# Thirteen idle products ahead of two transposes, and five pairs of them in the first cross attention's steps, on eight cores

## The diff under test

The products ahead of step P6 of units 0 and 1 become 13 where they were 1. The first half's cross attention of the fourth layer (j = 0) gets two products at each of its steps 0, 1, 2, 5 and 6, into bank 3; its step 4, where n is 11, gets none.

```diff
             if u < 2 and p < NP + NJ:
-                keep_warm(pe, (1, 1)[u], bank=7)
+                keep_warm(pe, 13 if p == NP else 1, bank=7)
...
             if j == 3:
                 keep_warm(pe, n, bank=0)
+            elif j == 0 and n < 11:
+                keep_warm(pe, 2, bank=3)
```

## The program it belongs to

```python
# six times: local attention over windows of 32 tokens, 16 heads of 64
qkv = x @ Wqkv; q, k, v = jnp.split(qkv, 3, -1)
q = l2norm(q) * qs; k = l2norm(k) * ksc
q = q * cos * scale + rotate_half(q) * sin * scale
k = k * cos * inv + rotate_half(k) * sin * inv
out = local_attention(q, k, v); x = out @ Wo + x
x = ffn_layer(shift_tokens(x), ...) + x
# then, with k = v = ctx (77 rows) and q = layernorm(x)
scores = jnp.einsum('bqd,bkd->bqk', qp, kp) * scale
probs = jax.nn.softmax(scores, axis=-1)
ctx = jnp.einsum('bqk,bkd->bqd', probs, vp)
x = x + jnp.einsum('bqd,ed->bqe', ctx, Wo) + bo
```

## The kernel as it stood

| what | value |
|---|---|
| time, median of 3 runs (range) | 801.21 us (799.6 to 803.77) |
| the profiled execution's own time | 802.39 us |
| span of its slowest core, core 2 | 800.6 us |
| spans of the other cores | 791.9 to 799.4 us |
| PE busy | 748.7 us, 94% of the span |
| DVE, ACT, POOL busy | 67%, 63%, 47% |
| the chain that ended last | PE 71%, DVE 17%, ACT 4%, issue 4%, POOL 2% |

### One profiled run, no edit

One profiled execution on the slowest core, in us unless ns is written; L12 is line 12 of the kernel. 1 busy time (PEld: TensorE's weight loads), 2 busy tenths in 40 slices (PEclk: granted clock), 3 DMA queues, 4 the chain that ended last, 5 costly groups with the idle time before them and its releaser, 6 DMA issues.

```text
span 800.6 us, 16995 instructions; the slowest of 8 cores (791.9 to 800.6 us)
## 1 busy us (share of the span) xinstructions
PE 748.7 (94%) x6607; PEld 529.3 (66%) x6608; DVE 533.2 (67%) x960; ACT 502.0 (63%) x891; POOL 373.1 (47%) x429
## 2 busy tenths in 40 slices
PE   8999898699999999999999999998989999899998
PEld 6764495566665766576567656665767888756677
DVE  3869555578769778976997598769771643347322
ACT  2654413477778877786778688778764675435353
POOL 3044304678477856866675778478731100000000
PEclk9999989889999999999999999999997999999999
DMA  7600000113023202321222222112152000400000
GB/s 205 193 2 0 1 2 0 27 34 104 18 54 98 82 4 78 94 61 44 68 64 61 54 61 61 61 53 55 27 175 106 1 1 28 184 1 1 1 1 7
DMA packets 21547, 43.44 MB, mean 54 GB/s; under 512 B 7677, under 2 KB 10972, under 8 KB 20060
## 3 DMA queue, kind: packets, MB, share of 16 engines
q1 hardware_dynamic: 21468, 42.36, 18.1%
HBM read 31.21 MB, written 0.13 MB: 39 GB/s over the span
## 4 chain that ended last, share of the span: by engine, by line
PE 71%; DVE 17%; ACT 4%; issue 4%; POOL 2%; DMA 0%; SPq 0%; DVEq 0%; POOLq 0%; ACTq 0%
PE PS L1083 11%; PE PS L1061 6%; PE PS L1044 6%; PE PS L1100 5%; PE PS L1573 5%; PE PS L1584 5%; PE PS L160 5%; PE PS L1089 4%; PE PS L1035 3%; DVE ARENA L1248 3%; PE PS L117 2%; DVE ARENA L1213 2%; DVE ARENA L1209 2%; DVE ARENA L1251 2%; DVE ARENA L603 2%
## 5 line engine op out<-in xcount | busy, mean ns | idle before, releaser
L1328 POOL TENSOR_TENSOR ARENA<-ARENA 128x256 f32<-128x256 f32 x192 | 135.5, 729 | 43.5 <-DVE ARENA L1248 43.1
L1083 PE MATMUL PS<-WQKV,Y 128*128 128x512 f32 x288 | 144.4, 606 | 0.7 <-DVE ARENA L1248 0.7
L1248 DVE TENSOR_TENSOR ARENA<-PS,ARENA 128x1024 f32<-128x1024 f32 x96 | 116.6, 1214 | 22.2 <-ACT ARENA L1173 21.0
L144 POOL TENSOR_TENSOR LN_R<-LN_S,NHALF 128x2 f32<-128x2 f32 (+1 forms) x32 | 21.6, 683 | 225.9 <-DVE LN_S L139 225.9
L1306 POOL TENSOR_TENSOR ARENA<-ARENA 128x768 f32<-128x768 f32 x48 | 70.0, 1472 | 71.9 <-DVE ARENA L1218 71.9
L1335 POOL TENSOR_TENSOR ARENA<-ARENA 128x512 f32<-128x512 f32 x96 | 97.2, 1044 | 9.7 <-ACT ARENA L1166 8.6
L1136 ACT ACTIVATE ARENA<-PS 128x512 f32<-128x512 f32 x96 | 57.3, 597 | 38.4 <-PE PS L1044 38.0
L1044 PEld LDWEIGHTS PS<-IDF,ARENA 128*128 128x128 f32 x384 | 42.1, 142 | 49.8 <-POOL ARENA L1306 23.6
L1173 ACT ACTIVATE ARENA<-PS 128x512 f32<-128x512 f32 x96 | 56.5, 599 | 26.4 <-PE PS L1083 23.8
L1187 ACT ACTIVATE ARENA<-PS 128x512 f32<-128x512 f32 x96 | 53.4, 604 | 23.4 <-PE PS L1089 23.3
L1044 PE MATMUL PS<-IDF,ARENA 128*128 128x128 f32 x384 | 61.6, 284 | 5.4 <-POOL ARENA L1306 4.5
(11 more groups left out here) (343 smaller groups left out, 1466.5 us busy)
## 6 DMA issues: line engine op xcount, KB each, us to landing
WQKV<-L1F_qkv SPq DMA_DIRECT2D x12, 768.0 KB, 4.7
MOEW<-MOEW SPq DMA_DIRECT2D x36, 256.0 KB, 3.3
MOEW<-L2F_w SPq DMA_DIRECT2D x4, 1024.0 KB, 7.3
MOEW<-L3F_w SPq DMA_DIRECT2D x4, 1024.0 KB, 6.0
WO<-L1F_wo SPq DMA_DIRECT2D x6, 512.0 KB
W<-L1F_w SPq DMA_DIRECT2D x6, 341.0 KB
MOEW<-MOEW SPq DMA_DIRECT2D x12, 128.0 KB, 3.2
MOEW<-L0F_g SPq DMA_DIRECT2D x1, 1024.0 KB, 6.8
```

The source lines that it names most:

```text
L1083: pe.matmul(PS[:, proj_bank(u, p), :], tokens(i % NS)[:, t * P:(t + 1) * P], W_QKV[:, g, q, :], start=True, stop=True).then_inc(p_proj, 1)
L1248: dve.tensor_tensor(L_T12[p % 2].rearrange("p k (h d) -> p k h d", h=8), raw, both, ALU.mult).then_inc(p_t12, 1)
L1328: ins = pool.tensor_tensor(qk[:, :, v, :], t1[:, :, v, :], t2[:, :, 1 - v, :], ALU.add)
```

## A guess before measuring

TensorE was taken to bound the kernel, its clock low in the touched stretches. Core 2: 800.6 - 6.5 + 1.2 = 795.3 us; core 4: 799.4 - 3.5 + 1.2 = 797.1 us; forecast 796.5 us, within 791 to 802 us.

## Measured

The edit saved 0.68% of the run time.

| | before | after |
|---|---|---|
| time, median of 9 runs (range) | 802.77 us (798.84 to 806.9) | 796.49 us (794.05 to 798.58) |
| ratio, 95% interval | | 0.9932 (0.9913 to 0.9951) |
| span of the slowest core in the profile | 800.6 us (core 2) | 793.6 us (core 1) |
| spans of the other cores | 791.9 to 799.4 us | 788.1 to 793.1 us |

A forecast was written before the change was run, and what follows sets the result against it.

The forecast's parts named there:

- Twelve more products of 0.23 us fit into 3.05 us and cost nothing: Ahead of unit 0's first transpose: twelve added idle products, 2.7 us, fit TensorE's 3.05 us idle time, free at full clock.
- 1.5 us for unit 0: Behind unit 0's wait: a full clock gives back 1.5 us of at most 2.4, GpSimd's steps holding some of it.
- 2 us for unit 1: Behind unit 1's wait, clock 0.64 at 160 us: a full clock gives back 2 us of at most 2.9.
- 3 us from the cross attention: Cross attention, clock 0.53 from 602 to 610 us: a full clock gives back 3 us of at most 3.8.
- 1.2 us for the pairs: Five pairs of idle products in the cross attention, 2.3 us in all: 1.2 us stays on TensorE's path.
- The rival, that the clock falls all the same and the kernel takes 808 us: 13 products at half speed put 3 us into each unit's path, pairs 1.2 us; slower by over 0.5%: chance 0.08.
- From cores to the kernel's time: Time is the last core's: core 2 comes to 795.3 us, core 4 to 797.1 us, so 796.5 us was taken.

## Looking back

### Why the prediction was right, and what in it was off

**What was measured and why.** The kernel became 0.7% faster (ratio 0.9932, 0.9913 to 0.9951) because TensorE's clock no longer falls behind two waits of 3 us for GpSimd in units 0 and 1, the first two of the 24 pieces of the local attention. From unit 0's first projection to the first transpose of attention weights, seven of eight cores took 35.3 to 36.1 us before and one 32.4, and all eight took 31.8 us (one 31.7) after. With the 13 products alone, on two chips, all 16 cores took 31.7 or 31.8 us there too. The granted clock tells the mechanism: on the slowest core before, TensorE was idle for 3.05 us at full clock, and the 5.2 us behind it ran at 0.50, that is 1.2 of 2.4 GHz; after, thirteen products whose result nobody reads filled all but 0.37 us of the wait, and the clock stayed at 1.00. It's the filling that counts and not the products: with the twelve added ones put behind the wait, the same stretch took 38.9 to 40.4 us. The Trainium skill, "TensorE: Matmul & The Clock Gate", section "HAM oscillation — how this bites in real kernels", has the same pattern, waits for data after which the next burst starts cold; this case's trace agrees behind 15 of the 16 waits of before (two on each of eight cores), with a wait for GpSimd in place of its DMA, but on five cores unit 0's first transpose still ran at full speed (0.65 or 0.66 us) and the clock fell behind it.

**Twelve more products of 0.23 us fit into 3.05 us and cost nothing: right.** They took 3.06 us together with the one that stood there, and the transpose started 10.9 us after the first projection product, before and after.

**1.5 us for unit 0: right for the slowest core.** From the first transpose to the next unit's first product the slowest core of before took 5.17 us, the slowest of after 3.72 us, 1.45 us less; five of the other cores of before lost only 0.9 to 1.0 us here, and one 0.6. GpSimd does hold the rest, as was forecast: the transposes now start 1.00 us apart, the length of its steps.

**2 us for unit 1: too small, the term that was mis-sized.** The same comparison gives 6.57 us before (159.48 to 166.05) and 3.62 us after (157.68 to 161.30), 2.95 us less, the whole of the 2.9 us that had been named as the most. L1089 is a transpose, L1083 the projection of the unit after; the lines are of the slowest core, first before and then after:

```profile
159.48 1.11 PE L1089 MATMUL PS<-IDF,ARENA 128*128 128x128 f32 x4 [3.02 <-POOL ARENA L1335]
...
162.85 1.06 PE L1089 MATMUL PS<-IDF,ARENA 128*128 128x128 f32 x4
...
166.05 2.74 PE L1083 MATMUL PS<-WQKV,Y 128*128 128x512 f32 x6
```

```profile
157.68 0.65 PE L1089 MATMUL PS<-IDF,ARENA 128*128 128x128 f32 x4 [0.34 <-POOL ARENA L1335]
...
159.54 0.60 PE L1089 MATMUL PS<-IDF,ARENA 128*128 128x128 f32 x4
...
161.30 2.74 PE L1083 MATMUL PS<-WQKV,Y 128*128 128x512 f32 x6
```

The term had been cut to 2 us because of GpSimd. But in unit 1 a step of scores stands between the first transpose and the second; by then GpSimd's results lay ready, and all of that work was TensorE's own at half clock. Nor is the term a fixed one: with the 13 products for unit 0 alone, unit 1 lost only 1.4 to 1.6 us, and one core of before lost nothing there.

**3 us from the cross attention less 1.2 us for the pairs of unread products at five of its steps: right in mechanism, a little low.** A core whose clock had fallen there took 41.9 us before and takes 39.4 us now, 2.5 us less, where 1.8 was forecast. A core at full clock took 38.4 us and now takes 39.4 us, so it pays 1.0 us, where 1.2 had been estimated. The full clock by itself is thus worth 3.5 us (41.9 less 38.4), where 3 had been taken.

**The rival, that the clock falls all the same and the kernel takes 808 us:** it did not happen on any of 8 cores; the clock was at 1.00 from 136 us to the end.

**From cores to the kernel's time: right by luck, through errors that cancel.** The prediction made core 4 the last one, with 797.1 us, because it was at 799.4 us before, and then gave 796.5 us as the time, 0.6 us less for no stated reason. That the median came to 796.49 us is no support for this step. First, core 4's late place came from the untouched start: 135.7 us up to unit 0, against 129.3 us after. This piece was 126.5 to 137.5 us over the cores of all traces, with no order by core. Second, the time of an execution lies 1.8 us above its slowest span (795.41 against 793.6 us), and this had not been added. Core 4's own pieces came out as forecast in the sum, 3.5 us saved in the two units and 1.0 us paid in the cross attention; but the 3.5 us were 0.9 in unit 0 and 2.8 in unit 1, less 0.1 behind them, and not 1.5 and 2.

**What stays open.** How much the pairs bring to the slowest core. Without them, in five traces with 40 cores, 17 cores kept a full clock and took 38.3 or 38.4 us in the cross attention, 8 took 38.8 to 40.0 us and 15 took 41.4 to 42.0 us, on average 39.8 us. With them all of 24 cores took 39.4 or 39.5 us. That is 0.4 us for the average core and more for the slowest of eight, at most the 2.6 us between 42.0 and 39.4. The times show no share of the pairs: with the pairs alone the ratio was 0.9977 (0.9856 to 1.0098), and with the 13 products alone five of six runs on another chip took 796.19 to 798.34 us (median 796.65), where both changes have a median of 796.49. Four executions of before on that chip, none with a core slowed for long, took 799.93 to 803.81 us. So the 13 products are the larger part by the pieces (3.7 us on most cores, against 2.5 us gained on some and 1.0 us paid on others), and these few times agree. How few products in front of a wait would still hold the clock was not tried.

### What to carry to other kernels

Where an engine feeds TensorE after a wait of some microseconds, read the granted clock behind the wait: what has to be added up is the work that runs slowly afterwards, not the idle time. Fill the wait with products that end just before the data comes; put them in front of the wait, one set for each wait, and weigh each against work that is ready, since there it costs its full length on every core.

With eight cores and a clock that falls on some and not on others, cut every core's span into pieces at the same instructions. Pieces that repeat to 0.1 us where nothing was changed show what a change does when the kernel's time, the maximum of eight, scatters by 4 us.

### What the runs showed of the hardware that was not expected

- A wait in the same place does not cost each core the same. Before, core 0 and core 2 both waited 3.05 us ahead of unit 0's transpose. Core 2 then took 36.1 us for the two units, core 0 only 32.4. The two cores' clocks fell and rose again at different places of the program: core 0 was at 1.00 in the 16 us from 152 us on, core 2 at 0.94 and 0.64. Core 0's second wait, of 3.02 us, did not bring the clock down at all; three of the 24 cores that ran without the 13 products took 32.3 or 32.4 us like it. So a wait of 3 us usually costs the clock here, but not always:

```profile
157.08 0.66 PE L1089 MATMUL PS<-IDF,ARENA 128*128 128x128 f32 x4 [3.02 <-POOL ARENA L1335]
```

- The clock also fell behind short waits. On core 2 before, TensorE waited for at most 0.68 us at a time from 584 us on, and still the clock was at 0.50 from 602 to 606 us. It fell in the cross attention on 23 of the 40 cores that ran without the pairs. Ten products of 0.22 us, some in waits and some not, kept it at 1.00 on all 24 cores that had them. Why it fell on one core and not on another isn't shown.
